# Four GNN layers in one kernel: node information no longer read per destination column, live list and last places listed per partition, 17 isolated-row steps moved

### Which function is being tuned?

```python
edge_index = jnp.stack([src, dst])
h = relu(layernorm(x)); x = x + gcn2(h, edge_index, W1, b1, W2, b2)      # two GCN convolutions, self loops
h = relu(layernorm(x)); x = x + propagate(h, src, dst)                   # 10 rounds, alpha 0.1
h = relu(layernorm(x)); x = x + spline(h, edge_attr, weight, edge_index) # 4x4 tent basis, sums by src
h = relu(layernorm(x)); x = x + gat(h, edge_index, w, fc_w, fc_b, bias)  # softmax by src, 4 heads
# a step of propagate: f = f * src_norm; agg = segment_sum(f[src], dst); f = 0.9 * agg * dst_norm + 0.1 * feat0
```

### Which lines change?

The live list is brought to the front of each partition by a search (8 largest of a row, then their removal, repeated) in three keys; 64 columns of it are scattered, and the other 132 only if some partition has more than 64. The six pieces of `infos` go: the place of each source's last edge is listed in the same way with two keys, scattered in 64 columns to a new table `t_source_last`, loaded back after the ten rounds and spread over the edges. Of the isolated-row steps 4 stay behind the live list and 17 run after the signal for the pair scatter. The output scatters, until now 98 ahead of the pair scatter, 14 right after it, 14 after the gather of `t_x2` rows and 70 after that of `t_x3` rows, become 0, 14, 60 and 122.

```diff
-INFO_SPLIT = (0, 28, 72, 108, 120, 126, 196)
+LISTED = 64
...
-DENSE = (7, 21)
+DENSE = (7, 4, 17)
 XBUFS = 3
 STAGES = 4
-OUT_SPLIT = (98, 112, 126)
-OUT_HALVES = (slice(0, OUT_SPLIT[0]), slice(OUT_SPLIT[0], COLS))
+OUT_SPLIT = (14, 74)
+OUT_HALVES = (slice(0, COLS // 2), slice(COLS // 2, COLS))
...
+            sp.dma_start(t_slast.rearrange("(p t) w -> p (t w)", p=P).rearrange("p (a n) -> p a n", a=2), blank[:, 0:2 * COLS].unsqueeze(1).to_broadcast([P, 2, 2 * COLS])).then_inc(S["live_cleared"], 16)
...
-                    if k + XBUFS < DSTEPS:
+                    if k + XBUFS < dense0[i + 1]:
                         dense_load(k + XBUFS)
 
-            for k in range(XBUFS):
-                dense_load(k)
+            def dense_open(i):
+                for k in range(dense0[i], dense0[i] + XBUFS):
+                    dense_load(k)
+
+            dense_open(0)
...
+            dense_open(1)
             dense_part(1)
...
+            sp.wait_ge(S["lasts_done"], 1)
+            sp.dma_start(cpay[:, :, :], t_slast.rearrange("(p t) c -> p t c", t=COLS)).then_inc(S["lasts_in"], 16)
+            sp.wait_ge(S["pair_ready"], 1)
+            sp.wait_ge(S["rows_stored"], 16 * 4)
+            dense_open(2)
+            dense_part(2)
...
+            act.wait_ge(S["out_counts_ready"], 1)
+            nc.scalar.activation(out_c[:, :], out_c[:, :], ACT.Sqrt).then_inc(S["out_roots_done"], 1)
...
-            infos(0)
-            pool.wait_ge(S["live_cleared"], 64)
+            pool.wait_ge(S["live_cleared"], 80)
             pool.wait_ge(S["pay_ready"], 1)
-            scatter(live_rows, idx, lambda t: cpay[:, t, :], SLOTS - 1, S["sorted_done"], 1)
+
+            def live_list(t0, t1):
+                for t in range(t0, t1):
+                    pool.indirect_dma_start(live_rows, offs(t, idx), cpay[:, t, :], None, bounds_check=SLOTS - 1, oob_is_err=False).then_inc(S["listed"], 16)
+
+            crowded = pool.value_load(groups_i[0:1, 3:4], min_val=1, max_val=P + 1)
+            live_list(0, LISTED)
+            with pool.If(crowded > 1):
+                live_list(LISTED, COLS)
+            pool.wait_ge(S["listed"], 16 * LISTED)
+            with pool.If(crowded > 1):
+                pool.wait_ge(S["listed"], 16 * COLS)
+            pool.sem_inc(S["sorted_done"], 1)
...
             gather(t_gcn, idx_q, lambda t: G16[:, t, :], 3 * per)
-            infos(1)
             pool.wait_ge(S["local_stored"], 32 * CHUNKS)
             pool.wait_ge(S["rows_stored"], 32)
             pool.wait_ge(S["live_counted"], 1)
-            pool.wait_ge(S["dense_stored"], 16 * DSTEPS)
+            pool.wait_ge(S["dense_stored"], 16 * dense0[2])
...
-            infos(2)
...
-            infos(3)
...
+            def lasts(t0, t1):
+                for t in range(t0, t1):
+                    pool.indirect_dma_start(t_slast, offs(t, SI), last_rows[:, t, :], None, bounds_check=SLOTS - 1, oob_is_err=False).then_inc(S["lasts_scattered"], 16)
...
-            infos(4)
...
-            infos(5)
-            pool.wait_ge(S["out_rows_ready"], 1)
+            pool.wait_ge(S["lasts_ready"], 1)
+            lasts(0, LISTED)
+            with pool.If(crowded > 1):
+                lasts(LISTED, COLS)
+            pool.wait_ge(S["lasts_scattered"], 16 * LISTED)
+            with pool.If(crowded > 1):
+                pool.wait_ge(S["lasts_scattered"], 16 * COLS)
+            pool.sem_inc(S["lasts_done"], 1)
+
             def scatter_out(t0, t1):
                 for t in range(t0, t1):
                     pool.indirect_dma_start(out, offs(t, idx_outd), B[:, t, :], None, bounds_check=N - 1, oob_is_err=False).then_inc(scat, 16)
 
-            scatter_out(0, OUT_SPLIT[0])
             pool.wait_ge(S["pair_ready"], 1)
             for t in range(COLS):
                 pool.indirect_dma_start(t_pair, offs(t, idx_pos), XD[:, t, :], None, bounds_check=SLOTS - 1, oob_is_err=False).then_inc(S["pair_scattered"], 16)
             pool.wait_ge(S["pair_scattered"], 16 * COLS)
             pool.sem_inc(S["sorted_done"], 1)
             pool.wait_ge(S["out_rows_ready"], 2)
-            scatter_out(OUT_SPLIT[0], OUT_SPLIT[1])
+            pool.wait_ge(S["dense_stored"], 16 * DSTEPS)
+            scatter_out(0, OUT_SPLIT[0])
             pool.wait_ge(S["rows_stored"], 16 * 4)
             pool.wait_ge(S["local_stored"], 48 * CHUNKS)
-            pool.wait_ge(scat, 16 * (COLS + OUT_SPLIT[0]))
             pool.wait_ge(S["lookup_ready"], 2)
             gather(t_x2, idx_q, lambda t: G[:, t, :], 5 * per)
-            scatter_out(OUT_SPLIT[1], OUT_SPLIT[2])
+            scatter_out(OUT_SPLIT[0], OUT_SPLIT[1])
             pool.wait_ge(S["rows_stored"], 16 * 6)
             gather(t_x3, SI, lambda t: XS[:, t, 0:F], 6 * per)
-            scatter_out(OUT_SPLIT[2], COLS)
-            pool.wait_ge(scat, 16 * COLS * 2)
+            scatter_out(OUT_SPLIT[1], COLS)
+            pool.wait_ge(scat, 16 * COLS)
...
+            def search(keys, found, a0, a1):
+
+                for t in range(a0, a1, 8):
+                    for key, most in zip(keys, found):
+                        v.max(most[:, t:t + 8], key[:, :])
+                    D()
+                    for key, most in zip(keys, found):
+                        v.match_replace(key[:, :], most[:, t:t + 8], key[:, :], 0.0)
+                    D()
...
+            def live_listed(a0, a1):
+
+                search(live_keys, live_found, a0, a1)
+                at = slice(a0, min(a1, COLS))
+                TS(count[:, at], iota_e[:, at], iota_e[:, 0:1], sm[:, 0:1], ALU.subtract, ALU.add)
+                TS(ofseg[:, at], live_found[0][:, at], 32768.0, None, ALU.is_ge)
+                D()
+                place_of(at)
...
+            for key, value in zip(live_keys, (pos[:, :], last_d[:, :], XS[:, :, INFO + 2])):
+                STT(key, columns_left[:, :], 32768.0, value, ALU.mult, ALU.add)
+            D()
+            for key in live_keys:
+                TT(key, key, live, ALU.mult)
+            D()
             v.wait_ge(S["live_rows_cleared"], 32)
-            v.tensor_copy(cpay[:, :, 0], pos[:, :])
-            v.tensor_copy(cpay[:, :, 1], last_d[:, :])
-            v.tensor_copy(cpay[:, :, 2], inv[:, OUT_S, :])
+            live_listed(0, LISTED)
+            crowded = v.value_load(groups_i[0:1, 3:4], min_val=1, max_val=P + 1)
+            with v.If(crowded > 1):
+                live_listed(LISTED, 200)
             signal("pay_ready")
...
+            TS(out_c[:, :], cpay[:, :, 2], 1.0, None, ALU.max)
+            signal("out_counts_ready")
+            v.wait_ge(S["out_roots_done"], 1)
+            v.reciprocal(cpay[:, :, 2], out_c[:, :])
...
+            def lasts(a0, a1):
+
+                search((key_q, key_l), (list_q, list_l), a0, a1)
...
+            v.memset(last_rows[:, :, 1:4], 0.0)
+            lasts(0, LISTED)
+            crowded = v.value_load(groups_i[0:1, 3:4], min_val=1, max_val=P + 1)
+            with v.If(crowded > 1):
+                lasts(LISTED, 200)
+            signal("lasts_ready")
...
-            v.wait_ge(S["infos_in"], 16 * COLS)
+            v.wait_ge(S["lasts_in"], 16)
+            spread("d", cpay[:, :, 0:1], junk[:, 0:COLS].unsqueeze(2), XD[:, :, INFO + 3:ROW], 1)
...
             signal("pair_ready")
+            v.wait_ge(S["rows_stored"], 16 * 4)
+            v.memset(prod[96:P, :], 1.0)
+            D()
+            dense(2)
...
             v.memset(within_p[:, 0::CHUNK], 0.0)
+            v.wait_ge(S["dense_stored"], 16 * DSTEPS)
...
```

More of the change, by code:

```diff
@@ L105, in gnn_kernel @@
     second_rows = nc.dram_tensor("second_rows", (SLOTS, 4), F32, kind="Internal").ap()
+    t_slast = nc.dram_tensor("t_source_last", (SLOTS, 4), F32, kind="Internal").ap()
     live_rows = nc.dram_tensor("live_rows", (SLOTS, 4), F32, kind="Internal").ap()
@@ L156, in gnn_kernel @@
         DI = sb("dst_i", [P, COLS], I32)
-        groups_i = sb("live_groups", [P, 3], I32)
+        slast = DI[:, :].bitcast(F32)
+        groups_i = sb("live_groups", [P, 4], I32)
         groups2_i = sb("second_groups", [P, 2], I32)
@@ L161, in gnn_kernel @@
         above = sb("levels_above", [P, 2, len(LEVELS[0])])
-        ends = sb("row_ends", [P, 3])
+        ends = sb("row_ends", [P, 4])
         sm = sb("small", [P, 8])
@@ L261, in gnn_kernel @@
         last_d, out_c = a_d, seg["p", "tail"]
+        last_rows = staged[:, 3, 0:4 * COLS].rearrange("p (t c) -> p t c", c=4)
         outer_t = (hT[:, 0:512], staged[:, 3, 0:512])
         in_spare, in_gathered = (t[:, 0:XBUFS * DN * F].rearrange("p (i t f) -> p i t f", t=DN, f=F) for t in (spare, G[:, COLS // 2:, :].rearrange("p t f -> p (t f)")))
-        dense_x = [(in_spare if k < dense0[1] else in_gathered)[:, k % XBUFS, :, :] for k in range(DSTEPS)]
+        in_rows = v_flat[:, F:F + XBUFS * DN * F].rearrange("p (i t f) -> p i t f", t=DN, f=F)
+        dense_x = [(in_spare if k < dense0[1] else in_gathered if k < dense0[2] else in_rows)[:, k % XBUFS, :, :] for k in range(DSTEPS)]
```

(143 more changed lines are left out.)

### What did one profiled run look like?

How to read it: one execution, slowest core, us unless ns; L and a number is a source line. 1 busy time by engine, 2 the same in 40 slices (tenths; PEclk the granted TensorE clock), 3 DMA queues, 4 the chain that set the end, 5 groups by cost and what they waited for, 6 DMA issues and landing times.

```text
span 3638.8 us, 21257 instructions
## 1 busy us (share of the span) xinstructions
PE 969.5 (27%) x4010; PEld 634.3 (17%) x4010; DVE 1917.4 (53%) x3907; ACT 317.7 (9%) x579; POOL 2684.5 (74%) x2512
## 2 busy tenths in 40 slices
PE   8925232666344312211000000000014403213320
PEld 2214221545222201000000000000014302211110
DVE  9958556888734565597232224000048855326770
ACT  4002000222111101100000000000001100000000
POOL 7777774776377777788776668777777787777777
PEclk9955555555555656555555555555557755555655
DMA  8253111111111101112101111000010030000000
GB/s 248 69 190 91 19 19 21 54 62 62 33 17 22 48 15 22 22 48 86 24 17 17 19 49 37 10 13 15 14 52 12 12 75 16 12 12 11 11 10 11
DMA packets 169791, 145.38 MB, mean 40 GB/s; under 512 B 113273, under 2 KB 154051, under 8 KB 168246
## 3 DMA queue, kind: packets, MB, share of 16 engines
q1 hardware_dynamic: 89718, 110.92, 9.2%
q0 software_dynamic: 79936, 33.18, 6.9%
HBM read 56.56 MB, written 88.45 MB: 40 GB/s over the span
## 4 chain that ended last, share of the span: by engine, by line
POOL 50%; issue 20%; DVE 15%; PE 7%; DMA 4%; DVEq 2%; ACT 1%; POOLq 1%; SPq 0%
POOL arena L965 23%; POOL arena L1006 6%; POOL arena L976 5%; POOL t_pair L1089 5%; POOL out_dram L1108 5%; POOL out_dram L1084 5%; PE wide L834 2%; PE products L785 1%; DVE arena L1332 1%; PE turned L830 1%; DMA t_x<-arena 1%; DMA arena<-in_x_dram 1%; DVE arena L1331 1%; POOL second_rows L1036 1%; DVE staged L1247 1%
## 5 line engine op out<-in xcount | busy, mean ns | idle before, releaser
L965 POOL DMA_INDIRECT arena<-t_x,dst_rows_early x392 | 441.1, 1125 | 119.4 <-issue 119.4
L976 POOL DMA_INDIRECT arena<-node_rows,dst_i x196 | 279.1, 1424 | 68.7 <-issue 64.0
L956 POOL DMA_INDIRECT live_rows<-dst_rows_early,index_i x196 | 222.0, 1133 | 110.4 <-issue 62.6
L965 POOL DMA_INDIRECT arena<-t_gcn,dst_rows_early x196 | 193.5, 987 | 119.8 <-DVEq L1123 60.4
L1084 POOL DMA_INDIRECT out_dram<-arena,out_dst_i x196 | 211.8, 1081 | 65.8 <-issue 59.1
L1108 POOL DMA_INDIRECT out_dram<-arena,index_i x196 | 201.7, 1029 | 66.6 <-issue 64.7
L965 POOL DMA_INDIRECT arena<-node_rows,src_i x196 | 202.7, 1034 | 61.6 <-issue 59.4
L965 POOL DMA_INDIRECT arena<-t_x,src_i x196 | 201.9, 1030 | 61.6 <-issue 59.4
L965 POOL DMA_INDIRECT dst_rows_early<-in_x_dram,place_i x196 | 196.0, 1000 | 60.4 <-issue 59.1
L1089 POOL DMA_INDIRECT t_pair<-arena,place_i x196 | 192.5, 982 | 62.4 <-issue 62.4
L777 PE MATMUL turned<-identity,staged 128*128 128x128 f32 (+1 forms) x302 | 76.5, 426 | 544.2 <-DVEq L1123 543.4
(11 more groups left out here) (515 smaller groups left out, 3665.4 us busy)
## 6 DMA issues: line engine op xcount, KB each, us to landing
node_rows<-arena SPq DMA_DIRECT2D x2, 7056.0 KB, 28.8
arena<-in_x_dram SPq DMA_DIRECT2D x28, 448.0 KB, 3.3
out_dram<-arena SPq DMA_DIRECT2D x28, 448.0 KB, 2.4
t_x<-arena SPq DMA_DIRECT2D x4, 3136.0 KB, 16.7
t_own<-arena SPq DMA_DIRECT2D x2, 3528.0 KB, 10.2
staged<-in_x_dram SPq DMA_DIRECT2D x14, 448.0 KB
t_second<-arena SPq DMA_DIRECT2D x2, 3136.0 KB
t_x<-staged SPq DMA_DIRECT2D x14, 448.0 KB, 2.6
```

Source lines behind the costliest of these rows:

```text
L956: pool.indirect_dma_start(view, offs(t, i), rows(t), None, bounds_check=limit, oob_is_err=False).then_inc(scat, 16)
L965: pool.indirect_dma_start(cols(t), None, table, offs(t, i)).then_inc(chunk_sem[c], 16)
L976: pool.indirect_dma_start(XD[:, t, INFO:ROW], None, node_infos, offs(t, DI)).then_inc(S["infos_in"], 16)
```

### How long did it take before?

| what | before |
|---|---|
| time, median of 3 | 3645.78 us (3641.9 to 3646.53) |
| the profiled execution: time, span | 3640.56 us, 3638.8 us |
| GpSimd (POOL) busy | 2684.5 us, 74% |
| VectorE (DVE) busy | 1917.4 us, 53% |
| TensorE (PE) busy | 969.5 us, 27% |
| ScalarE (ACT) busy | 317.7 us, 9% |
| chain that ended last | POOL 50%, issue 20%, DVE 15%, PE 7%, DMA 4% |
| bytes moved by DMA | 145.38 MB, 40 GB/s |

### What was expected?

GpSimd's back-to-back indirect DMA issue sets the pace, except that the t_gcn gather waits for VectorE. Sum -212 - 34 + 25, about -221 of 3645.8: 3425 us, between 3375 and 3480; faster 0.96.

### What happened to the run time?

Run time went down by 6.0%.

The changed kernel takes 3428.62 us (median of 4 runs, 3427.24 to 3429.47); in the same session the kernel before took 3646.16 us (4 runs, 3641.9 to 3649.21). The ratio is 0.9404, 95% interval 0.9388 to 0.942: 217.5 us less.

A forecast was written before the change was run, and what follows sets the result against it.

The forecast's parts named there:

- The gather's start: Gather of t_gcn rows behind the live list: 284 + 60 - 103 - 28, some 212 us earlier.
- The list of 64: Live list on GpSimd: 64 columns at 1.45 us each, some slow at its start, about 103 us instead of 284.
- the search: Ahead of the live list: 48 passes of the three-key search at 0.36 us and some small operations, about 28 us.
- GpSimd's list would be the later of the two: At the gather of t_gcn rows: its start now comes behind GpSimd, no longer behind VectorE's isolated-row steps.
- VectorE done with its steps: Behind the live list: with 4 of 21 isolated-row steps left, 15.3 us each, VectorE is 260 us earlier.
- The node reads in the middle: Of the 196 node reads, 1.77 us each, the middle 80 mostly filled waits for stores; about 34 us come back.
- Ahead of the pair scatter: 70 reads and 98 output scatters, taken as 240 us, give way to 64 place scatters, reload and spread, about 120.
- The 17 isolated-row steps beside the pair scatter: On VectorE, idle there: 260 us of steps fit beside the pair scatter's 255 us, expected to lengthen by 14.
- the pair done 108 us earlier: End of the pair scatter: done about 108 us earlier, with the 17 steps beside it.
- steps at half pace: Strongest slower case: 17 steps and DMA traffic beside the pair scatter at half pace, 520 us; end about 3690 us; slower 0.02.
- The output scatters that come back: Behind the pair scatter: 98 output scatters, 46 before the last row store, 52 at the end; 138 us less 6.
- the lead falls by 26.7: The tail, with the pair scatter's gain and the output scatters that return behind it: loses about 25 us.

### Why was the prediction right, and where a term of it missed?

**Main cause.** The change is worth 217.5 us (3428.6 against 3646.2) because GpSimd's gather of t_gcn rows starts 215.3 us earlier, at 740.7 instead of 956.1. It starts when the later of two is done: GpSimd's scatters of the live list, or VectorE's isolated-row steps. Before, the list ended at 895.7 and VectorE was ready at 955.1; now they are done at 738.4 and 734.4. Neither half does it alone: with the 21 steps put back behind the list the kernel took 3655.1 us, GpSimd waiting 249.3 us for VectorE; with 196 columns of the list and the steps still moved, 3595.6; with both put back, 3648.6. Two costs that ran one after the other would have made this last one 167 us slower than the first. In all four kernels the time follows the start of that gather. With the change it starts 215 us earlier and the kernel is 217.5 us faster. Beside the other three the kernel before took 3642.7 us: with 196 columns the gather starts 43 us earlier and the kernel is 47 faster, with the steps back 30 later and 12 slower, with both back 25 later and 6 slower. The last two do without the 18 us by which the 17 moved steps lengthen the pair scatter (the 196 scatters to `t_pair`).

**The gather's start, forecast 212 us earlier: 215.3.** The list of 64 took 101.2 us (forecast 103) and began 26.1 us later behind the search (28). That GpSimd's list would be the later of the two held, but only by 4 us. The forecast had VectorE done with its steps 260 us earlier; it was 220.7. The forecast counted the search for the list alone and not for the steps behind it, which began 33 us later: 25 us of other work, the search above all, and 7.6 of waiting for their first rows. The 4 steps left took 66.8 us instead of 61. With a list quicker by more than 4 us this would have shown in the time.

**The node reads in the middle, forecast 34 us: 26.7, the term that missed.** The lead (by how much a stage starts earlier than in the kernel before) grows from 215.3 to 242.1 between that gather's start and the end of the ten rounds of the second layer. That most of these reads had filled waits was right: with 98 of them put back, 190.8 us of GpSimd's time, the kernel took 3453.5 us, only 25 us more. What the forecast did not price is that a gather which starts earlier runs into what the reads had run into. The 36 reads ahead of the gather of t_prop rows had lain beside 32 passes, two additions and a copy of VectorE, and three of them were slow there, in the timeline before:

```profile
1622.13 12.98 POOL L976 DMA_INDIRECT arena<-node_rows,dst_i  x1 [0.30 <-issue]
1635.41 6.45 POOL L976 DMA_INDIRECT arena<-node_rows,dst_i  x1 [0.30 <-issue]
1642.17 9.74 POOL L976 DMA_INDIRECT arena<-node_rows,dst_i  x1 [0.30 <-issue]
```

Without the reads that gather gains 40 us more (lead 268.3), but now lies beside the same operations itself and takes 84.1 us instead of 58.4.

**Ahead of the pair scatter, forecast 120 us won: 122.0** (lead 242.1 to 364.1). 70 reads and 98 output scatters, 244 us with the gaps around them, gave way to 64 scatters of the last places (109.5 us) and 10.5 us in which the places are loaded back and VectorE spreads them. The places cost about what the 70 reads had cost (120.0 against 114.9 us); the gain here is the 98 output scatters (126.0 us), and they come back.

**The 17 isolated-row steps beside the pair scatter fit, as forecast.** On VectorE they took 15.3 us each, as behind the live list before, and ended 10 us before that scatter. It grew from 254.6 to 272.3 us, 17.7 against the forecast 14; with the steps put back behind the list it took 254.6 again. (The forecast has the pair done 108 us earlier; its own terms, 120 less 14, give 106. Measured: 104.) The strongest way to a slower end, steps at half pace, did not come.

**The output scatters that come back, forecast 132 us net: 133.** 46 more of them ahead of the gather of t_x3 rows lengthen that stretch by 63 us, 52 more ahead of the last scatters theirs by 70. From the end of the ten rounds to the last scatter the lead falls by 26.7 (forecast 25), which takes back what the ten rounds had won. That fits the runs: the kernel that keeps all of this, but has list and steps as before, took 3648.6 us and gained nothing.

### What carries over to other kernels?

Where a stage waits for two engines, read from the trace when each is ready. Shortening one side alone brings no more than the gap between them: here that gap was 59 us, moving VectorE's steps alone brought 47, and the two sides shortened together brought 215. Work moved off such a stage goes where its engine lay idle, and a serial engine's work that is merely moved behind another of its stages comes back in full: here 126 us of output scatters came back as 133. Before pricing small DMAs by their count, look at what GpSimd would wait for without them.

### What did the runs show of the hardware?

Single indirect DMAs of GpSimd, three in four of which take 0.94 to 1.0 us in this trace, took 6 to 14 times as long beside some VectorE operations and not beside others. The timeline after, VectorE and then GpSimd:

```profile
1379.83 12.43 DVE L1923 TENSOR_TENSOR_SCAN arena<-same_d,arena 128x196 f32<-128x196 f32 x27
...
1393.28 15.30 DVE L1928 SCALAR_TENSOR_TENSOR arena<-head_d,carry,arena 128x196 f32<-128x196 f32 x32
...
1408.66 6.69 DVE L1930 TENSOR_TENSOR arena<-arena,dst_rows_early 128x6272 f32<-128x6272 f32 x1
...
1415.85 6.69 DVE L1934 TENSOR_TENSOR arena<-arena 128x6272 f32<-128x6272 f32 x1
...
1422.66 3.43 DVE L1936 COPY arena<-arena 128x6272 f32<-128x6272 f32 x1
```
```profile
1391.95 1.07 POOL L1025 DMA_INDIRECT arena<-t_prop,dst_rows_early  x1 [0.30 <-issue]
1393.33 0.94 POOL L1025 DMA_INDIRECT arena<-t_prop,dst_rows_early  x1 [0.30 <-issue]
1394.57 1.08 POOL L1025 DMA_INDIRECT arena<-t_prop,dst_rows_early  x1 [0.30 <-issue]
1395.95 13.46 POOL L1025 DMA_INDIRECT arena<-t_prop,dst_rows_early  x1 [0.30 <-issue]
1409.71 6.46 POOL L1025 DMA_INDIRECT arena<-t_prop,dst_rows_early  x1 [0.30 <-issue]
1416.47 9.74 POOL L1025 DMA_INDIRECT arena<-t_prop,dst_rows_early  x1 [0.30 <-issue]
```

Beside the scans an issue takes 1.07 us. The 32 passes of line 1928 follow each other without idle time, one every 0.47 us. Beside the first of them two issues take 0.94 and 1.08 us; the third lasts through the other 27 or so and ends 0.8 us behind the last. The next ends 0.8 us behind the first addition, and the one after it 0.1 us behind the copy. The three issues took 29.7 us, 26.8 more than three of 0.94 us, which covers the 25.7 us by which that gather grew. The same three show in all six traces of this case, 12.0 to 13.5, 6.5 and 9.7 us beside the same operations, whether GpSimd issued reads of `nodes` (the kernel before), reads of t_gcn rows (98 reads put back) or the gather of t_prop rows. So it is not one of these transfers that makes them slow.

The Trainium skill, "SBUF — State Buffer", section "SBUF: two separate sides", says that VectorE and GpSimd share a pair of ports which one of them holds alone for a whole instruction, and that GpSimd cannot write its DMA descriptors while VectorE runs an operation in a 2-port performance mode, which an fp32 copy brings on. That the issue of 9.74 us lasts to the end of the copy agrees with it; the first 6 us of it lie beside the second addition. The same section has VectorE operations with two inputs in SBUF hold the pair only against a GpSimd operation that reads SBUF. Lines 1928, 1930 and 1934 are of that kind, beside which issues took 13.46 and 6.46 us; so are the scans, beside which they took 1.07. Whether an issue reads SBUF in that sense, no run here shows. No run took these operations away either, so the cause is read from the traces and not shown by an experiment.
